# Mix block: the experts' addition ahead of the scaled inputs, two PSUM banks for the channel sums and four for the states

**Profiler page.** How to read it: one execution, slowest core, us unless ns; L and a number is a source line. 1 busy time by engine, 2 the same in 40 slices (tenths; PEclk the granted TensorE clock), 3 DMA queues, 4 the chain that set the end, 5 groups by cost and what they waited for, 6 DMA issues and landing times. The chain is left out here.

```text
span 2026.9 us, 22043 instructions
## 1 busy us (share of the span) xinstructions
PE 1669.0 (82%) x6616; PEld 747.4 (37%) x6616; DVE 1511.9 (75%) x2254; ACT 998.1 (49%) x1524; POOL 892.4 (44%) x662
## 2 busy tenths in 40 slices
PE   7388999999999999999987678687886869878465
PEld 7252534536253443526233123233332323323032
DVE  6446474564646466454658999999999999999998
ACT  3115435252533435253565756656575665657542
POOL 2710000000000000000349787978788887877863
PEclk9988989899898989999879677898877788887666
DMA  5573451536364351626234232433424233341520
GB/s 192 197 117 106 78 147 43 89 108 104 105 93 131 58 121 66 105 98 107 88 110 168 104 116 95 129 118 119 145 84 157 95 125 109 119 147 54 166 94 11
DMA packets 103331, 223.83 MB, mean 110 GB/s; under 512 B 12913, under 2 KB 65266, under 8 KB 99554
## 3 DMA queue, kind: packets, MB, share of 16 engines
q1 hardware_dynamic: 100194, 214.70, 38.2%
q0 software_dynamic: 3072, 8.37, 1.3%
HBM read 169.57 MB, written 53.48 MB: 110 GB/s over the span
## 5 line engine op out<-in xcount | busy, mean ns | idle before, releaser
L1325 POOL TENSOR_TENSOR work<-rep,bc 128x1024 f32<-128x1024 f32 x256 | 596.4, 2355 | 152.8 <-PE ps L1657 144.3
L1554 DVE TENSOR_TENSOR_SCAN ps<-ps,work 128x512 f32<-128x512 f32 x512 | 624.0, 1219 | 14.1 <-POOL work L1325 8.3
L1447 ACT ACTIVATE ps<-rep,a_neg 128x512 f32<-128x512 f32 x512 | 344.9, 688 | 294.2 <-DVE work L1560 292.2
L832 DVE TENSOR_REDUCE m<-ps 128x1 f32<-128x512 f32 x512 | 328.1, 685 | 164.0 <-PE ps L967 160.4
L719 ACT ACTIVATE prob<-ps 128x1024 f32<-128x1024 f32 x256 | 257.5, 1021 | 233.2 <-PE ps L991 231.4
L1560 DVE TENSOR_TENSOR work<-ps,bc 128x512 f32<-128x512 f32 x512 | 344.2, 672 | 0.0
L637 POOL TENSOR_TENSOR m_parts<-m,nil 128x16 bf16<-128x16 f32 x32 | 7.0, 220 | 590.0 <-DVE m L832 590.0
L1632 PE MATMUL ps<-xn_sb,front_w 128*128 128x512 f32 (+1 forms) x448 | 214.4, 632 | 33.3 <-ACT xn_sb L1381 33.3
L1657 PE MATMUL ps<-work,pick 128*32 128x512 f32 x1024 | 163.5, 717 | 83.5 <-DVE work L1560 83.5
L967 PE MATMUL ps<-k_st,q_st 96*128 96x512 bf16 x512 | 202.3, 439 | 35.6 <-DVE m L832 25.4
L991 PE MATMUL ps<-q_st,k_st 99*128 99x512 bf16 x512 | 166.5, 423 | 0.9 <-DVE e_rest L808 0.4
(11 more groups left out here) (206 smaller groups left out, 2004.2 us busy)
## 6 DMA issues: line engine op xcount, KB each, us to landing
rep<-rep_rows SPq DMA_DIRECT2D x128, 512.0 KB, 6.3
front_w<-in_w SPq DMA_DIRECT2D x32, 1024.0 KB, 8.5
bc<-bc_rows SPq DMA_DIRECT2D x32, 512.0 KB, 4.7
rep_rows<-inputs SPq DMA_DIRECT2D x32, 512.0 KB, 5.4
qk_parts<-parts SPq DMA_DIRECT2D x96, 128.0 KB
q_st<-qk_parts SPq DMA_DIRECT2D x96, 128.0 KB, 10.1
k_st<-qk_parts SPq DMA_DIRECT2D x96, 128.0 KB, 11.5
dispatch<-zeros SPq DMA_DIRECT2D x4, 1280.0 KB, 10.6
```

The lines of the kernel that those rows point to most:

```text
L832: nc.vector.tensor_reduce(m[:, g % 2, qt, 2 * pair + i:2 * pair + i + 1], ps[:, S0 + i, :], AX.X, ALU.max).then_inc(s_reduced, 1)
L1325: nc.gpsimd.tensor_tensor(work[:, n % WS, :, :], rep[:, g % RS, 2 * h:2 * h + 2, 1, :], bc[:, k, 0, :].unsqueeze(1).broadcast_to([P, 2, SE ...
L1447: nc.scalar.activation(state(m), rep[:, g % RS, 2 * h + i, 0, :], ACT.Exp, scale=a_neg[:, c, 2 * h + i, k:k + 1]).then_inc(decay_ready, 1)
L1554: nc.vector.tensor_tensor_scan(state(m), state(m), work[:, n % WS, i, :], 0.0, ALU.mult, ALU.add).then_inc(state_ready, 1)
```

**Starting point.**

- median of 3 runs: 2026.71 us
- profiled execution, own time: 2028.68 us
- its span in the profile: 2026.9 us
- VectorE busy in the span: 1511.9 us (75%)
- TensorE matmul busy: 1669.0 us (82%)
- ScalarE busy: 998.1 us (49%)
- GpSimd busy: 892.4 us (44%)
- mean granted TensorE clock: 0.864 of full speed

**Task.**

```python
xn = _layernorm(x)
x = x + attention(xn) + moe_ffn(xn)            # first layer; x is (8, 512, 256)
xn = _layernorm(x)
x = x + mamba(xn) + quantised_linear(xn)       # second layer: the mix block

# mamba: 512 channels, 16 states each, sequence 512
u = silu(conv1d(x_part) + conv_b); delta = softplus(dt_low @ dt_proj.T + dt_b)
dA  = exp(delta[..., None] * A)                       # decay
dBu = delta[..., None] * B[:, :, None, :] * u[..., None]   # drive
h = dA * h + dBu                                      # scan over the sequence
y = einsum('bdn,bn->bd', h, C) + u * D                # read, summed over the 16 states
out = (y * silu(z)) @ out_proj.T
```

**Change tried.** PLACES, the number of PSUM banks that the states take in turn, goes from five to four. The bank that comes free becomes a second bank for the channel sums: even channel blocks use bank 4, odd ones bank 5, and the seed waits for the gating two blocks back, not one. Three steps are issued elsewhere: the weighing of the expert rows on ScalarE four pieces earlier, their addition to x1 on GpSimd two pieces earlier, and the four scaled inputs (one per channel block, on GpSimd) one piece later each.

```diff
--- before.py
+++ after.py
@@ -55,7 +55,7 @@
 PIECES = DC * QUADS * BLOCKS // 2
 PER_CHUNK = PIECES // DC
 WS = 8
-PLACES = 5
+PLACES = 4
 XS = 4
 QS = 3
 US = 8
@@ -73,10 +73,10 @@
 
 
 PE_AT = {"turn_x": (-2, -2), "x": (0, 2, 4, 6), "turn_quant": (9, 9), "bc": 12, "dt": (14, 14, 16, 16), "z": (23, 24, 26, 27)}
-ACT_AT = {"weigh": -11, "normalise": -3, "turned": (0, 0), "x": (4, 6, 8, 10), "round": 5, "silu_u": 11, "quant": (12, 12), "rows": 14,
+ACT_AT = {"weigh": -15, "normalise": -3, "turned": (0, 0), "x": (4, 6, 8, 10), "round": 5, "silu_u": 11, "quant": (12, 12), "rows": 14,
           "dt": (16, 16, 18, 18), "softplus": 20, "z": (26, 27, 29, 30), "silu_z": 31}
 DVE_AT = {"max": 0, "statistics": -8}
-POOL_AT = {"gather": -16, "add": -6, "root": -1, "down": 7, "up": 10, "input": 25}
+POOL_AT = {"gather": -16, "add": -8, "root": -1, "down": 7, "up": 10, "input": 26}
 OUT_PROJ, OUT_COPY = (18, 19, 20, 21), (22, 24)
 LATE_PROJ, LATE_COPY = (9, 10, 11, 12), (13, 15)
 FRONT_LOADS = 6
@@ -1120,7 +1120,7 @@
         quant_t = [quant_own[:, 0, :, :], quant_own[:, 1, :, :], fr["quant_t"]]
 
         ps = ctx.enter_context(nc.psum_tensor("ps3", [P, 8, SEQ], F32))
-        YB, TB = 5, (6, 7)
+        YB, TB = (4, 5), (6, 7)
 
         dt_w, dt_low = rows_w[2 * NS:, :], x_rows[2 * NS:, :]
         bias, one_row = rows_w[0:1, 0:DM], rows_w[0:1, DM:DM + P]
@@ -1565,7 +1565,7 @@
                         dve.wait_ge(sz_ready, b)
                     else:
                         dve.wait_ge(z_taken, DC)
-                    nc.vector.tensor_tensor(sz[:, b % 2, c, :], ps[:, YB, :], sz[:, b % 2, c, :], ALU.mult).then_inc(y_ready, 1)
+                    nc.vector.tensor_tensor(sz[:, b % 2, c, :], ps[:, YB[c % 2], :], sz[:, b % 2, c, :], ALU.mult).then_inc(y_ready, 1)
 
                 def quantise_weights():
                     flat = fw_raw.rearrange("p t c -> p (t c)")
@@ -1644,9 +1644,9 @@
                     nc.tensor.matmul(ps[:, bank, :], dt_w[:, c * P:(c + 1) * P], dt_low[:, :], start=True, stop=True).then_inc(dt_done, 1)
 
                 def seed(b, c):
-                    if c or b:
-                        pe.wait_ge(y_ready, b * DC + c)
-                    nc.tensor.matmul(ps[:, YB, :], d_diag[:, c, :], u[:, (b * DC + c) % US, :], start=True, stop=False)
+                    if b * DC + c > 1:
+                        pe.wait_ge(y_ready, b * DC + c - 1)
+                    nc.tensor.matmul(ps[:, YB[c % 2], :], d_diag[:, c, :], u[:, (b * DC + c) % US, :], start=True, stop=False)
 
                 def sum_states(k):
 
@@ -1654,7 +1654,7 @@
                     for n in (2 * k, 2 * k + 1):
                         for i in range(2):
                             j = 2 * (n % 2) + i
-                            x = nc.tensor.matmul(ps[j * CH:(j + 1) * CH, YB, :], pick[:, :], work[:, n % WS, i, :],
+                            x = nc.tensor.matmul(ps[j * CH:(j + 1) * CH, YB[n // PER_CHUNK % 2], :], pick[:, :], work[:, n % WS, i, :],
                                                  start=False, stop=(n % PER_CHUNK >= PER_CHUNK - 2))
                     x.then_inc(summed, 1)
```

**Effect.** The kernel now needs 1.3% more time.

The changed kernel takes 2051.68 us (median of 4 runs, 2050.10 to 2055.89) against 2026.03 us: ratio 1.0133, 95% interval 1.0119 to 1.0147, so it is slower by some 26 us. Its profiled execution took 2050.85 us, with a span of 2049.1 us.

The account below looks back on a forecast made before the run. The prediction took VectorE to set the pace in the mix block; decays later behind normalise, all costs included, added 23 us less about 3 for slack, giving 2046 us, range 2034 to 2055, with chance 0.88 of slower.

Parts of the forecast that it names:

- VectorE sets the pace: Mix block: VectorE bounds it, its 512 scans waiting only 14.1 us in all, 5.8 us of that for decays.
- The addition moved ahead ends five waits of 2.2 us: Statistics waiting for the experts' addition: five waits of about 2.2 us go, one of about 14 us stays: -11 us.
- Four banks leave ScalarE too little slack for a function with two table loads: Scans behind softplus and silus of u and z: about 2 us more waiting in each of seven sequences, +15 us.
- The gain from the addition is taken back behind normalise: Where VectorE no longer waits for the addition, it waits for decays behind normalise, which starts about 3 us later.
- ScalarE comes 2.9 us late to the steps that the output projection waits for: Later dt steps and the weighing among them delay ScalarE by some 2.9 us where TensorE's output projection waits.
- GpSimd has the same work ahead of that root as before.: GpSimd before the next sequence's root: work unchanged, so normalise still starts only when the root comes, about 3 us later.
- 3.4 us for each of six sequences, 3 in the seventh, less 3 for slack: Decays behind normalise come later by these amounts per sequence, all costs included: +23 us less about 3 for unseen slack.
- The second sum bank gives perhaps 1 us: Second bank for channel sums: touches VectorE little, perhaps -1 us.
- The other side, 2015 us: Strongest opposing case: ScalarE catches up through idle time, only the statistics' waits go, 2015 us; chance of faster 0.06.

**Why the prediction was right, and where its steps missed.**

The changed kernel takes 2051.68 us against 2026.03, a ratio of 1.0133. The forecast was slower, 2046 us, 2034 to 2055, and it holds, 3 us below its upper end. The main cause is the fifth state bank that was taken away: with PLACES 4 alone the kernel took 2047.20 us against 2026.85, and its loop over the pieces (from the first scan to the last) 961.8 us against 939.1; the whole change made that loop 966.1. The rest comes from the three steps issued elsewhere, called the moves here.

**VectorE sets the pace.** Right. Its instructions take the same time (512 scans of 1219 ns in both traces); its waits for decays rose from 5.8 to 41.4 us, its waits for the experts' addition fell from 25.3 to 14.3, and the balance of 24.6 us is nearly the measured 25.7. With the gatings' waits for TensorE's sums, none in the loop before and 2.1 us now, VectorE waits 26.7 us more in the loop, and the loop is 27.0 us longer.

**The addition moved ahead ends five waits of 2.2 us.** Right: 11.0 us fewer, and only the wait ahead of the loop is left.

**Four banks leave ScalarE too little slack for a function with two table loads.** Right, by cause and size: 0.9 us per function was forecast, and the scans waited 0.97 us behind the silu of u and 0.88 us behind the softplus and behind the silu of z, seven times each, 19.1 us in all. The kernel before had already waited 0.63 us six times behind the silu of z, 3.8 us, so the added cost is 15.3 us, where 15 us was forecast. With PLACES 4 alone the same 21 waits appear, of 0.88 to 0.98 us. With Exp in place of the silu in the changed kernel, which leaves out the table loads, keeps ScalarE's durations and makes u and z other values, the 0.97 and the 0.88 us of the two were gone, and it took 2037.98 us; that gain of 14 us is not all the missing bank's, as the kernel before had the 3.8 us too.

**The gain from the addition is taken back behind normalise.** Right, and it is the step that kept the forecast from the wrong side. Normalise waits for the root on GpSimd, the root stands behind the drives, and the drives behind TensorE's sums. VectorE arrives sooner and waits for the same thing at the next place: 3.5 to 5.1 us in each of five sequences where the kernel before waited 0.3 to 0.6. Putting the root two pieces earlier in the changed kernel took these waits to under 0.5 us and the kernel to 2036.06 us. The moves and that earlier root, with five state banks and one sum bank, gave 2017.25 us, where the moves alone gave 2032.92.

**ScalarE comes 2.9 us late to the steps that the output projection waits for, by the missing bank and the weighing.** The size is right: the output projection starts 2.7 to 3.9 us later in the five sequences that have one of this kind, counted from the scan behind the silu of z. The weighing has little part in it: with PLACES 4 alone, the weighing at its old place, it starts 2.8 us later, and with the moves alone it is not late in three of five sequences and about 1 us late in two. An estimate gives the same: one bank less takes one tile, 1.72 us by the distance between scans, from ScalarE's lead, and the wait behind the silu of u adds 0.97.

**"GpSimd has the same work ahead of that root as before."** True of the work, but not of its waiting, and here the step fell short: the moves are not neutral. With five banks and the moves alone the kernel lost 6 us (2032.92, ratio 1.0031). The addition now comes before a drive and the first scaled input no longer fills the wait for TensorE's sum: GpSimd idles 1.43 us there against 0.35, and from the first drive after TensorE's release to the root it is 34.8 us against 33.8 in four of five sequences. The changed kernel has the same 34.8.

**3.4 us for each of six sequences, 3 in the seventh, less 3 for slack.** Four banks alone make a sequence 3.4 to 3.5 us longer, five times over, so that the 3.4 fits this part. In the changed kernel these five grew by 3.4 to 5.4 us, 22.4 us in all against 17 forecast, and about 1 us each of it is GpSimd's idle time that the step above left out. The sixth was a miscount: the first sequence of the loop has no output projection of an earlier one, no wait of that kind appears behind its normalise, and it grew by 1.8 us. The seventh, with the rest of the loop, grew by 2.9. The 3 us of slack had no source in any row, and none was found. In all 27.0 us against some 20: the miscount hides part of what the other two terms missed, and that is luck; the time came out 6 us above the likeliest case.

**The second sum bank gives perhaps 1 us.** It gives nothing: with one sum bank the changed kernel's loop took 966.0 us against 966.1. TensorE no longer waits at the seeds (28.9 us before, none after), but by the program the sums behind a seed wait for reads that VectorE does after the gating anyway.

**The other side, 2015 us, if only the statistics' waits go.** That time exists, but not for this change: it took five banks and the earlier root as well (2017.25 us).

By the loop, four banks alone cost 22.7 us and the moves alone 6.9, together 29.6, against 27.0 for both. Counted as VectorE's waits in the loop it is 20.8 and 7.4 against 26.7, so the two overlap by about 1.5 us; the rest stands in no wait, and its cause is open.

**What to carry to other kernels.**

With a ring of N buffers between two engines, ask of each step of the feeding engine how long it is away at a stretch, table loads included, and set that against the time that N buffers cover; the average load says nothing (ScalarE was busy 49% of the span before and after). When a wait is moved or removed, look for the next place where the same engine meets the same chain: the gain counts only if that chain comes sooner too. And an in-order engine that waits for a fixed event is best given other work just there: moving that work away costs the wait again.

**What the runs showed of the hardware.**

A VectorE tensor_scalar on SBUF, 32 elements per partition, takes 0.18 us, but up to 2.3 us when a GpSimd instruction has begun just ahead of it: it started 0.08 us after a drive of 2.36 us and ended 0.04 us after the drive's end. Over seven such instructions that made 11.0 us against 3.0 in the kernel before. The Trainium skill (SBUF — State Buffer, "Who interferes with whom") tells of a port pair that VectorE and GpSimd share, held for a whole instruction by whichever issues first. It names tensor_scalar among the instructions that can enter a two-port mode and then need the pair, and says that outside those modes an instruction with at most one SBUF input does not contend. The trace agrees: the tensor_scalar waited out the drive, while scans and reads, which take one input from PSUM, kept their 1.22 and 0.67 us beside running drives.
